# T1 made early and in place, T3 made from T2, products and output additions reordered in a Strassen feed-forward network

## What was changed

PRODUCTS, the order in which TensorE takes the seven products, becomes P1, P2, P3, P5, P6, P7, P4. T1 (in place of the second chunk of h) is made one block at a time: for l1 during the output projection (group 0) or during layer 0 (group 1), for l2 during the pairs of l1. T3 is T2 - b11 instead of b22 - h's second chunk, so it comes after T2. At a stage's first pair VectorE now makes T2, then (after P1 + P2 and the next codes of P1 and P2) T3, the next P5 code, and T4. The next P7 code moves behind the sums of P7 and P5. The sums go to other buffers, and in l2 the additions to the output stand at the end of the pair (that of c11 in its middle, except in the first pair).

```diff
-PRODUCTS = ("P1", "P2", "P3", "P7", "P5", "P6", "P4")
+PRODUCTS = ("P1", "P2", "P3", "P5", "P6", "P7", "P4")
...
         def code_s3(j):
+            code_two(j, "P7", a11, a21, 2, 0)
+
+        def code_s1(j):
             e.wait_ge(d_raw[1], 16 * (j + 1))
-            code_two(j, "P7", a11, a21, 0, 0)
-
-        def code_s1(j):
-            code_two(j, "P5", a21, a22, 2, SUM)
+            code_two(j, "P5", a21, a22, 0, SUM)
...
+        def operand_1(layer, gr, k):
+
+            if layer == "l2":
+                e.wait_ge(r_h2, 64 * gr + 4 * k + 4)
+            else:
+                emptied(e, ("l0", gr, k))
+                emptied(e, ("l0", gr, 16 + k))
+            b11, t1, b21, b22 = blocks(layer, k)
+            e.tensor_tensor(t1, t1, b11, op=ALU.subtract).then_inc(r_T[1], 1)
...
-                    e.tensor_tensor(t3, b22, t1, op=ALU.subtract).then_inc(r_T[3], 1)
-                elif part == 1:
-                    e.wait_ge(r_T[3], base + k + 1)
-                    e.tensor_tensor(t1, t1, b11, op=ALU.subtract).then_inc(r_T[1], 1)
-                elif part == 2:
+                if t == 2:
                     e.wait_ge(r_T[1], base + k + 1)
-                    e.tensor_tensor(t2, b22, t1, op=ALU.subtract).then_inc(r_T[2], 1)
+                    e.tensor_tensor(out, b22, t1, op=ALU.subtract).then_inc(r_T[2], 1)
                 else:
                     e.wait_ge(r_T[2], base + k + 1)
-                    e.tensor_tensor(t4, t2, b21, op=ALU.subtract).then_inc(r_T[4], 1)
+                    e.tensor_tensor(out, t2, b11 if t == 3 else b21, op=ALU.subtract).then_inc(r_T[t], 1)
...
             residual(n - 1)
+            if 8 <= n < 24:
+                operand_1("l1", 0, n - 8)
...
             if n == 29:
+                code_s1(0)
                 code_s3(0)
-                code_s1(0)
                 code_minus_a22(0)
...
                 for n in range(35, 64):
                     diff0(n)
+                    if n >= 53:
+                        operand_1("l1", 1, n - 53)
+                for k in range(11, 16):
+                    operand_1("l1", 1, k)
...
             if i == 0:
-                operands(layer, gr, 3)
-                operands(layer, gr, 1)
+                if layer == "l2":
+                    operand_1("l2", gr, 15)
+                operands(layer, gr, 2)
             emptied(e, key + ("P1",))
             plus(key + ("P2",), c11, su).then_inc(drained[U[key + ("P2",)][1]], 1)
-            if layer == "l2":
+            if more:
+                code_a(j + 1)
+            if i == 0:
+                operands(layer, gr, 3)
+            if more:
+                code_s1(j + 1)
+            if i == 0:
+                operands(layer, gr, 4)
+            if layer == "l1" and i:
+                operand_1("l2", gr, i - 1)
+            plus(key + ("P6",), su, su).then_inc(drained[U[key + ("P6",)][1]], 1)
+            emptied(e, key + ("P6",))
+            plus(key + ("P5",), sw, su).then_inc(r_v, 1)
+            emptied(e, key + ("P3",))
+            e.wait_ge(r_v, j + 1)
+            e.tensor_tensor(s3[:], s3[:], sw[:], op=ALU.add).then_inc(r_c12, 1)
+            if layer == "l2" and i:
                 e.wait_ge(r_xres, n + 2)
                 emptied(e, key + ("P2",))
                 add_half(n, 0, c11)
-            if more:
-                code_a(j + 1)
-            if i == 0:
-                operands(layer, gr, 2)
-            if i == 0:
-                operands(layer, gr, 4)
+            plus(key + ("P7",), su, su).then_inc(drained[U[key + ("P7",)][1]], 1)
+            emptied(e, key + ("P7",))
+            e.wait_ge(r_c12, j + 1)
+            plus(key + ("P5",), sw, su).then_inc(drained[U[key + ("P5",)][1]], 1)
             if more:
                 code_s3(j + 1)
-                code_s1(j + 1)
...
+            emptied(e, key + ("P5",))
+            plus(key + ("P4",), su, su).then_inc(drained[U[key + ("P4",)][1]], 1)
             if layer == "l2":
-                add_half(n, 1, su)
-                emptied(e, key + ("P5",))
-                add_half(n + 1, 1, s3)
-            plus(key + ("P4",), sw, sw).then_inc(drained[U[key + ("P4",)][1]], 1)
-            if layer == "l2":
+                e.wait_ge(r_xres, n + 2)
+                if i == 0:
+                    add_half(n, 0, c11)
+                add_half(n, 1, s3)
+                add_half(n + 1, 1, sw)
                 emptied(e, key + ("P4",))
-                add_half(n + 1, 0, sw)
+                add_half(n + 1, 0, su)
             if more:
                 code_minus_a22(j + 1)
```

More of the change, by code:

```diff
@@ L623, in act_prog @@
                 e.wait_ge(r_c12, j + 1)
-                e.activation(h2[:, i, 512:1024], su[:], AF.Relu, scale=tcol("sgh")).then_inc(r_h2, 1)
+                e.activation(h2[:, i, 512:1024], s3[:], AF.Relu, scale=tcol("sgh")).then_inc(r_h2, 1)
                 emptied(e, key + ("P5",))
-                e.activation(h2[:, 16 + i, 512:1024], s3[:], AF.Relu, scale=tcol("sgh")).then_inc(r_h2, 1)
+                e.activation(h2[:, 16 + i, 512:1024], sw[:], AF.Relu, scale=tcol("sgh")).then_inc(r_h2, 1)
                 emptied(e, key + ("P4",))
-                e.activation(h2[:, 16 + i, 0:512], sw[:], AF.Relu, scale=tcol("sgh")).then_inc(r_h2, 1)
+                e.activation(h2[:, 16 + i, 0:512], su[:], AF.Relu, scale=tcol("sgh")).then_inc(r_h2, 1)
             else:
@@ L842, in code_s3, with blocks @@
         def code_s3(j):
+            code_two(j, "P7", a11, a21, 2, 0)
+        def code_s1(j):
             e.wait_ge(d_raw[1], 16 * (j + 1))
-            code_two(j, "P7", a11, a21, 0, 0)
-        def code_s1(j):
-            code_two(j, "P5", a21, a22, 2, SUM)
+            code_two(j, "P5", a21, a22, 0, SUM)
         def code_minus_a22(j):
             code_sign(j, "P4", a22, MP1)
-        def operands(layer, gr, part):
+        def blocks(layer, k):
             h = hid[layer]
-            base = 16 * (2 * gr + (layer == "l2"))
-            for k in range(16):
-                b11, t1, b21, b22 = h[:, k, 0:512], h[:, k, 512:1024], h[:, 16 + k, 0:512], h[:, 16 + k, 512:1024]
-                t2, t3, t4 = [T_sb[layer, t][:, k, :] for t in (2, 3, 4)]
-                if part == 3:
-                    if layer == "l2":
[L861 to L866, removed]
-                    e.tensor_tensor(t3, b22, t1, op=ALU.subtract).then_inc(r_T[3], 1)
-                elif part == 1:
-                    e.wait_ge(r_T[3], base + k + 1)
-                    e.tensor_tensor(t1, t1, b11, op=ALU.subtract).then_inc(r_T[1], 1)
-                elif part == 2:
@@ new lines, in blocks, with operands @@
+            return h[:, k, 0:512], h[:, k, 512:1024], h[:, 16 + k, 0:512], h[:, 16 + k, 512:1024]
+        def operand_1(layer, gr, k):
[6 more added lines that the diff above has]
+            e.tensor_tensor(t1, t1, b11, op=ALU.subtract).then_inc(r_T[1], 1)
+        def operands(layer, gr, t):
+            base = 16 * (2 * gr + (layer == "l2"))
+            if t == 2:
+                for p in PRODUCTS if PAIR_N[layer, gr, 0] else ():
+                    full(e, PAIRS[PAIR_N[layer, gr, 0] - 1] + (p,))
+                if layer == "l1":
+                    for m in range(28 if gr else 31, 32):
+                        emptied(e, ("l0", gr, m))
+            for k in range(16):
+                b11, t1, b21, b22 = blocks(layer, k)
+                out = T_sb[layer, t][:, k, :]
+                t2 = T_sb[layer, 2][:, k, :]
+                if t == 2:
```

## The program it belongs to

```python
xn = _layernorm(x)
x = x + attn(xn) + ffn(xn)

def ffn(x):                      # k0 (2048,4096), k1 (4096,4096), k2 (4096,1024): booleans
    h = concatenate([x, -x], axis=-1)
    h = s0 * (h @ where(k0, 1.0, -1.0))
    h = relu(h) * 2
    h = s1 * (h @ where(k1, 1.0, -1.0))
    h = relu(h) * 2
    return s2 * (h @ where(k2, 1.0, -1.0))
```

## The kernel as it stood

| what | value |
|---|---|
| time, median of 3 runs | 1669.21 us (1667.74 to 1916.55) |
| the profiled execution's own time | 1662.47 us |
| its span on the slowest core (core 6) | 1660.9 us (cores 1641.5 to 1660.9) |
| PE (TensorE matmul) busy | 1532.9 us, 92% |
| DVE (VectorE) busy | 1058.8 us, 64% |
| POOL (GpSimd) busy | 425.4 us, 26% |
| ACT (ScalarE) busy | 418.1 us, 25% |
| L468, the matmuls of the Strassen products | 1016.2 us, 4480 matmuls |
| mean granted TensorE clock, core 6 | 0.970 |

### One profiled run, no edit

One profiled execution on the slowest core, in us unless ns is written; L12 is line 12 of the kernel. 1 busy time (PEld: TensorE's weight loads), 2 busy tenths in 40 slices (PEclk: granted clock), 3 DMA queues, 4 the chain that ended last, 5 costly groups with the idle time before them and its releaser, 6 DMA issues.

```text
span 1660.9 us, 21336 instructions; the slowest of 8 cores (1641.5 to 1660.9 us)
## 1 busy us (share of the span) xinstructions
PE 1532.9 (92%) x7170; PEld 691.1 (42%) x7184; DVE 1058.8 (64%) x1468; ACT 418.1 (25%) x525; POOL 425.4 (26%) x166
## 2 busy tenths in 40 slices
PE   3999789999988999999998499999999999999788
PEld 2444344434433444444443144444344444444233
DVE  5118999999788545655556578336654554555776
ACT  2216677757401111111111000331111111111000
POOL 2000112111011323322332244000332332333363
PEclk8999999999999999999999799999999999999899
DMA  9904114211232111111114465220111111111533
GB/s 217 172 1 134 38 34 83 45 32 64 80 123 77 39 51 39 47 43 46 44 39 121 102 161 138 77 77 26 51 39 51 38 40 50 39 51 31 135 120 121
DMA packets 48969, 121.02 MB, mean 73 GB/s; under 512 B 5344, under 2 KB 21856, under 8 KB 48480
## 3 DMA queue, kind: packets, MB, share of 16 engines
q1 hardware_dynamic: 41664, 96.58, 19.9%
q0 software_dynamic: 4896, 14.69, 5.6%
q10 hardware_dynamic: 2304, 8.39, 1.6%
HBM read 115.45 MB, written 18.87 MB: 81 GB/s over the span
## 4 chain that ended last, share of the span: by engine, by line
PE 69%; DVE 14%; issue 8%; DMA 3%; POOL 2%; ACT 2%; SPq 1%; DVEq 0%; POOLq 0%; ACTq 0%
PE ps L468 49%; PE ps L349 10%; DVE mem L740 3%; PE ps L410 2%; DMA xr<-x_fm 2%; PE ps L446 2%; PE ps L367 2%; PE ps L375 2%; DVE w L700 1%; DVE l_T L876 1%; POOL w_P L1001 1%; POOL w_P L995 1%; DVE bnd L735 1%; DMA raw<-k2t 1%; PE ps L417 1%
## 5 line engine op out<-in xcount | busy, mean ns | idle before, releaser
L468 PE MATMUL ps<-h_sb,w_P 128*128 128x512 f16 x2560 | 577.6, 384 | 25.2 <-POOL w_P L1001 19.1
L468 PE MATMUL ps<-l_T,w_P 128*128 128x512 f16 x1920 | 438.6, 382 | 36.6 <-DVE l_T L873 36.6
L468 PEld LDWEIGHTS ps<-h_sb,w_P 128*128 128x128 fp8e4 x2560 | 252.7, 99 | 337.0 <-issue 43.2
L995 POOL TENSOR_TENSOR w_P<-w_P,w_P 128x2048 fp8e4<-128x2048 fp8e4 x40 | 153.1, 3828 | 823.2 <-PE ps L468 528.4
L468 PEld LDWEIGHTS ps<-l_T,w_P 128*128 128x128 fp8e4 x1920 | 188.5, 98 | 274.6 <-issue 58.3
L1001 POOL TENSOR_TENSOR w_P<-w_P,w_P 128x2048 fp8e4<-128x2048 fp8e4 x40 | 158.7, 3967 | 11.1 <-POOL w_P L995 11.1
L825 DVE TENSOR_TENSOR w_P<-raw,raw 128x512 int32<-128x512 int32 x40 | 27.7, 691 | 176.4 <-PE ps L468 172.1
L624 ACT ACTIVATE h_sb<-sum_u,tcols_sb 128x512 f16<-128x512 f32 x32 | 23.1, 722 | 453.9 <-DVE sum_u L936 453.9
L980 POOL TENSOR_TENSOR ret_sb<-mem 128x512 bf16<-128x512 f32 x32 | 45.2, 1413 | 338.6 <-DVE mem L743 338.6
L349 PE MATMUL ps<-xn_sb,w 128*128 128x512 f16 x512 | 119.8, 391 | 12.6 <-ACT h_sb L474 7.1
L819 DVE TENSOR_SCALAR w_P<-raw 128x512 int32<-128x512 int32 x120 | 116.7, 1001 | 21.3 <-DMA raw<-k2t 21.3
(11 more groups left out here) (114 smaller groups left out, 1412.0 us busy)
## 6 DMA issues: line engine op xcount, KB each, us to landing
raw<-k1t SPq DMA_DIRECT2D x64, 512.0 KB, 3.6
xt<-x_tm SPq DMA_DIRECT2D x16, 512.0 KB, 9.4
k0r<-k0t SPq DMA_DIRECT2D x64, 128.0 KB, 2.3
k0r<-k0b SPq DMA_DIRECT2D x64, 128.0 KB, 2.7
acc_d<-ob SPq DMA_DIRECT2D x8, 1024.0 KB, 4.1
raw<-k2t SPq DMA_DIRECT2D x16, 512.0 KB, 5.0
accb<-acc_d SPq DMA_DIRECT2D x16, 512.0 KB, 8.3
xr<-x_fm SPq DMA_DIRECT2D x16, 512.0 KB, 9.6
```

The lines of the kernel that those rows point to most:

```text
L468: mm = e.matmul(ps, lhsT=wp8[prod][:, kc, :], rhs=operand(layer, prod, kc), start=(kc == 0), stop=(kc == 15))
L995: e.tensor_tensor(wp8["P6"][:], wp8["P5"][:], wp8["P1"][:], op=ALU.subtract, saturate=False).then_inc(r_w8["P6"], 1)
```

## Expected

The prediction took TensorE as the bound except at the start of each of the four Strassen stages. Its terms, 7 + 8.5 + 2 x 3.5 = 22 us off 1669, gave 1648 us, range 1636 to 1668.

## Measured

The kernel now needs 0.64% more time.

The changed kernel takes 1679.24 us (median of 6 runs, 1676.31 to 1738.0), the kernel before 1668.47 us (6 runs on the same chip). The ratio of the undisturbed runs is 1.0064, with a 95% interval of 1.0048 to 1.0081: slower by 0.6%. In both kernels some executions are much longer, with one die at a lower granted clock; the ratios leave them out.

The account below looks back on a forecast made before the run.

Parts of the forecast that it names:

- TensorE bounds a stage except at its start, and the steady pairs stay as they are: Inside the four Strassen stages: matmuls run without a gap, so reordered products and sums should bring nothing there.
- 7 us in l1 of group 1: Start of that stage: P3 of the second pair starts at about 1170.4 instead of 1174.4; with slow matmuls 7 us.
- 8.5 us in the first l1 stage: Start of l1, group 0: P3 of the second pair starts about 6 us earlier; with slow matmuls 8.5 us.
- 3.5 us in each l2 stage: l2 starts: most of the wait stays; one pass fewer and P4 waiting for T4 leave 2 us, with the clock 3.5.
- T4 runs through while GpSimd waits: Stage starts: condition for the 22 us sum, supported by a 2.97 us GpSimd addition beside an unlengthened 5.45 us pass.
- the rival: GpSimd's code sums hold T4 back 8 us each stage: l1 gains vanish, l2 loses 5 us a stage; no separate chance.
- A longer tail costs 1.5 us, a shorter wait before layer 0 returns it: Output additions' tail costs 1.5 us; a shorter wait before layer 0 of group 1 returns it.
- the prediction's condition: At stage starts, the forecast sum needs VectorE's T4 pass to run through while GpSimd waits.

## Review

### Why the prediction was wrong

The main cause of the measured outcome (1679.24 us, where 1648 was forecast) is that the change starts GpSimd's two code sums (P6 = P5 - P1 and P3 = P2 - P6 for the next pair) beside VectorE work with which they exclude each other: in each such overlap shown here, one of the two stood still. VectorE's pass that makes T4, 5.45 us when GpSimd is idle, took 12.71 us in the first l1 stage and 16.99 us in both l2 stages, and TensorE waited for it. With one wait added, so that GpSimd starts after T4, the changed kernel took 1661.92 instead of 1679.24 us, 0.32% under the kernel before instead of 0.64% over it. With only T4 moved behind the codes and so beside the sums, the kernel before took 1692.92 instead of 1666.43 us; about three quarters of TensorE's new waits there (34.5 of 45.8 us on core 6) lie within the held pass, the others before it, since it also starts later.

- *TensorE bounds a stage except at its start, and the steady pairs stay as they are.* Right for l1: 14 pairs take 338.4 us before and after. Not for l2, as the last point shows.
- *With T1 made early and P5's code ahead of T4, P3 of the second pair no longer waits for GpSimd; 7 us in l1 of group 1.* Right: that wait, 19.1 us in four places, is gone, and the first two pairs there take 48.34 instead of 55.26 us, 6.9 us less. This is the one stage in which T4 kept its 5.45 us.
- *8.5 us in the first l1 stage.* Wrong. Its first two pairs take 6.6 us less, but its first product starts 8.9 us later, mostly because the very first P5 code is now made ahead of P7's, and P7's beside GpSimd's sums: two operations of 0.69 and 0.43 us took 4.12 and 3.86 us. The prediction put this swap at nothing. Putting only it back shortened the wait before that product from 13.7 to 6.8 us (4.8 before the change; the last 2 us were not explained) and left the time at 1679.46 us, since T4 then is still held for 12.70 us; with GpSimd waiting for T4 as well, the kernel took 1658.75 us.
- *3.5 us in each l2 stage, where T3 now waits for the DMA of the codes.* On core 6 the wait did stay in group 0 (23.4 us, 23.6 before), but the first two pairs lost 7.1 and 3.0 us, because T4 took 11.5 us longer in each. With GpSimd waiting for T4 and the very first P5 code made last (both edits), they take 4.4 and 8.0 us less than before, of which 1.1 and 3.8 us are a shorter wait at the codes; so with T4 free, 3.5 us a stage was about right.
- *T4 runs through while GpSimd waits.* This is the step that failed. It was read from one row: a GpSimd addition that took 2.97 us while VectorE's pass kept its 5.45 us. That addition began when the pass had 0.8 us left; it showed that GpSimd can wait for the end of a pass, not that it can't get in. In three of the four stages it got in. The prediction named this case and priced it at 1680 us, 1 us from the measured time, but its range ended at 1668: the rival was weighed far too lightly. That the price came so near is in part luck. It had T4 held back 8 us in each stage; measured were 7.3 us in the first l1 stage, none in the second, which kept its gain of 6.9 us, and 11.5 us in l2; and the lost start of the first l1 stage, which it didn't have, made up for a part. The kernel before showed that GpSimd can hold VectorE up: an addition of two sums in SBUF (L936) took 2.29 us on average over 40 pairs, and 0.69 us in the last pair, which has no GpSimd sums beside it.
- *A longer tail costs 1.5 us, a shorter wait before layer 0 returns it.* Wrong in the second half: that wait grew from 3.1 to 4.5 us on core 6, to 8.5 us on the slowest, and to 8.7 to 11.7 us over the cores once T4 was freed. The addition of output block c11 and P7's code now stand in the middle of the l2 pair's sums, where each meets GpSimd. With c11's addition put back to the pair's end, on top of both edits, the wait was 5.1 to 5.9 us. This stretch holds 8.0 us of what the kernel with both edits lacks on core 6 (59.56 instead of 51.59 us for the last two l2 pairs). By its ratio that kernel gains 8 us and not the 22 us that were forecast; what takes the remainder on the slowest core stays open.

The Trainium skill, SBUF — State Buffer, section Who interferes with whom, says that VectorE and GpSimd share a pair of SBUF ports, that an operation of VectorE with two SBUF inputs contends with a GpSimd instruction that reads SBUF, and that whoever issues first blocks the other for the whole instruction. The traces agree where T4, the two-input operations of P7's code and the output additions wait for the end of a GpSimd sum (5.45 us grew to 16.99, 0.69 to 4.12, 0.69 to 4.30), while sums with one input in PSUM keep their 0.7 us beside it. No run shows the ports themselves. By that rule the prediction's condition could hold only if VectorE kept the ports between its operations, which the Trainium skill doesn't promise; that it held in one stage of four, with GpSimd's sum waiting for the rest of the pass, the rule doesn't explain.

### What to carry to other kernels

When an order is changed so that a helper engine starts earlier, look at what then runs beside it, not only at what comes before it: here sums that started 7.3 us earlier in an l2 stage (8.3 instead of 15.6 us after VectorE began the codes of P1 and P2), and others like them, lengthened a pass that the bottleneck was waiting for by 7.3 to 11.5 us, and a wait that holds the helper back made the kernel faster. Put operations with one input in PSUM beside a GpSimd instruction that works on SBUF (they kept their 0.7 us here), and keep passes with two SBUF inputs out of its way. One row that seems to show who yields to whom is worth little: look for the opposite outcome in the same trace before building on it.

### What the runs showed of the hardware that wasn't expected

- Who yields is not fixed. In the changed kernel a GpSimd sum that came 1.73 us into a pass of 16 back-to-back VectorE operations waited for the rest of the pass on all eight cores (7.40 instead of 3.83 us). One that came 0.23 to 1.63 us into the same pass in the other group (1.63 on core 0, 1.32 on core 6) got in on all eight, and T4 took 12.71 us. The time into the pass alone doesn't decide: in the kernel before, on core 1, an addition of x that came 1.46 us into the T1 pass waited for its end (two additions in 8.49 us, 2.34 us each when alone), and the pass kept its 5.45 us. The sums' starts bear the first case out: 1168.80 and 1176.46, 7.66 us apart, against 4.09 us between the starts of the two sums in the kernel in which GpSimd waits for T4. The Trainium skill, Perfetto Trace Analysis, section GPSIMD Engine Instruction, advises such start-to-start spacing over GpSimd's reported spans; here both tell the same. What decides between the two outcomes is open.
- Where GpSimd got in, VectorE got one or two operations in between two GpSimd instructions (0.27 us apart at the two sums), and not the rest of its pass: T4 moved by two chunks at the first sum's start, two at the second's, and one at each of the two additions of x.
- An operation with only one SBUF input can be held as well: the last step of P7's first code, on 128x512 int32, took 3.86 instead of 0.43 us beside GpSimd's second sum.
